# First attention of a perceiver block: who issues the key copies, what runs beside the last pair, where the second pair's scores begin

**Trace summary.** How to read it: one execution, slowest core, us unless ns; L and a number is a source line. 1 busy time by engine, 2 the same in 40 slices (tenths; PEclk the granted TensorE clock), 3 DMA queues, 4 the chain that set the end, 5 groups by cost and what they waited for, 6 DMA issues and landing times.

```text
span 732.9 us, 10906 instructions
## 1 busy us (share of the span) xinstructions
PE 606.7 (83%) x3891; PEld 392.8 (54%) x3896; DVE 480.4 (66%) x944; ACT 383.8 (52%) x668; POOL 206.2 (28%) x204
## 2 busy tenths in 40 slices
PE   7989897997897999999896956667903989779997
PEld 4355453453443455578753422225602767679997
DVE  2337766896675850269863699999499373456775
ACT  2332465776565775444553667663742323546664
POOL 1031251999700000000000002442040001068884
PEclk9999678999878995599897997777965999899999
DMA  8575707456617053080481000000000298000000
GB/s 226 86 113 64 90 5 97 64 70 87 90 19 98 9 131 83 11 277 19 118 214 45 2 0 0 0 1 0 1 0 0 94 429 366 0 1 1 2 2 16
DMA packets 31369, 53.73 MB, mean 73 GB/s; under 512 B 11090, under 2 KB 24378, under 8 KB 29122
## 3 DMA queue, kind: packets, MB, share of 16 engines
q1 hardware_dynamic: 30836, 49.11, 28.6%
q10 hardware_dynamic: 480, 3.93, 3.6%
HBM read 37.02 MB, written 1.10 MB: 52 GB/s over the span
## 4 chain that ended last, share of the span: by engine, by line
PE 57%; DVE 26%; ACT 5%; issue 4%; SPq 4%; ACTq 2%; DMA 2%; DVEq 1%; POOL 0%; POOLq 0%
PE PS L725 10%; PE PS L695 9%; PE PS L1122 7%; DVE y L1863 5%; PE PS L679 5%; DVE EB L1905 4%; PE PS L1136 3%; PE PS L992 3%; PE PS L1003 3%; DVE mxp L1644 2%; PE PS L647 2%; ACTq L1220 2%; PE PS L607 2%; DVE m L1867 1%; PE PS L880 1%
## 5 line engine op out<-in xcount | busy, mean ns | idle before, releaser
L1644 DVE TENSOR_REDUCE mxp<-PS 128x1 f32<-128x1024 f32 x128 | 153.9, 1222 | 58.3 <-PE PS L679 56.4
L1216 ACT ACTIVATE prob<-PS 128x512 f32<-128x512 f32 x256 | 141.3, 596 | 85.1 <-PE PS L695 63.7
L695 PE MATMUL PS<-qst,kst 51*128 51x256 f32 x512 | 121.7, 354 | 16.4 <-ACT prob L1216 15.4
L695 PEld LDWEIGHTS PS<-qst,kst 51*128 51x128 f32 x512 | 84.8, 220 | 91.8 <-ACT prob L1216 82.5
L679 PE MATMUL PS<-kst,qst 49*128 49x512 f32 x256 | 110.6, 511 | 6.3 <-DVE mxp L1644 6.3
L725 PE MATMUL PS<-prob,vst 128*17 128x256 f32 x1024 | 99.1, 455 | 0.0
L1587 POOL TENSOR_TENSOR AM<-AM,EB 128x4096 f32<-128x4096 f32 x4 | 35.4, 8862 | 127.4 <-ACT EB L1355 127.4
L1122 PE MATMUL PS<-z_part,gu_part 128*128 128x256 f32 x432 | 61.5, 295 | 1.0 <-POOL gu_part L1597 0.7
L1122 PEld LDWEIGHTS PS<-z_part,gu_part 128*128 128x128 f32 x432 | 56.7, 200 | 1.6 <-POOL gu_part L1597 0.7
L1863 DVE MAX8 y<-Asc 128x8 f32<-128x128 f32 x256 | 50.9, 276 | 5.7 <-ACT Asc L1330 5.7
L679 PEld LDWEIGHTS PS<-kst,qst 49*128 49x128 f32 x256 | 46.5, 205 | 13.6 <-DVE mxp L1644 11.0
(11 more groups left out here) (380 smaller groups left out, 1047.6 us busy)
## 6 DMA issues: line engine op xcount, KB each, us to landing
gup<-in_gupT_dram SPq DMA_DIRECT2D x4, 2048.0 KB, 23.6
kst<-k_hi SPq DMA_DIRECT2D x22, 256.0 KB, 8.2
down<-in_downT_dram SPq DMA_DIRECT2D x4, 1024.0 KB, 25.5
ctxT<-in_ctxT_dram SPq DMA_DIRECT2D x6, 512.0 KB, 6.7
ctxn<-in_ctx_dram SPq DMA_DIRECT2D x1, 3072.0 KB, 16.5
kst<-k_lo SPq DMA_DIRECT2D x11, 256.0 KB, 9.1
kst<-k_hi ACTq DMA_DIRECT2D x10, 256.0 KB, 8.8
ctxT<-in_ctxT_dram SPq DMA_DIRECT2D x1, 2048.0 KB, 8.6
```

The source lines that it names most:

```text
L695: last = nc.tensor.matmul(bank(4 + i % 2)[:, u * T:(u + 1) * T], kst[b:b + 51, p % STACKS, (2 * j + u) * P:(2 * j + u + 1) * P], qst[b:b + ...
L1216: nc.scalar.activation(prob[:, i % BUFS, :], bank(4 + i % 2), ACT.Exp, scale=HD ** -0.5)\
L1644: nc.vector.reduce_max(mxp[:, par, s:s + 1], PS[:, 2 * par:2 * par + 2, :].rearrange("p a b -> p (a b)"), AX).then_inc(S("s_free"), 1)
```

**Old kernel.**

| what | value |
|---|---|
| median of 3 runs | 741.91 us (731.9 to 742.01) |
| the profiled execution: its time, its span | 734.7 us, 732.9 us |
| busy: TensorE, VectorE, ScalarE | 606.7, 480.4, 383.8 us |
| chain that ended last: TensorE, VectorE, ScalarE | 57%, 26%, 5% |
| the chain's share of ScalarE's own DMA issues (L1220) | 2% |
| one exp of a slot (L1216, 128x512), 256 of them | 0.596 us |

**Task.**

```python
def _L0_xattn_ref(x, context, context_mask, Wq, Wk, Wv, Wo):
    q = (x @ Wq).reshape(B, N, HEADS, hd).transpose(0, 2, 1, 3)
    k = (context @ Wk).reshape(B, M, HEADS, hd).transpose(0, 2, 1, 3)
    v = (context @ Wv).reshape(B, M, HEADS, hd).transpose(0, 2, 1, 3)
    scores = jnp.einsum('bhid,bhjd->bhij', q, k) * scale
    max_neg = -jnp.finfo(scores.dtype).max
    scores = jnp.where(context_mask[:, None, None, :], scores, max_neg)
    attn = jax.nn.softmax(scores, axis=-1)
    out = jnp.einsum('bhij,bhjd->bhid', attn, v)
    out = out.transpose(0, 2, 1, 3).reshape(B, N, DIM)
    return out @ Wo
```

**Modification.** SyncE now issues the key copies of both heads; ScalarE issues none. Ahead of the last pair's row of maxima SyncE issues only the first part of the weights, and the other two parts behind it. `idle_scores` is new: from the slots at which no scores of a next pair are left, a score matmul whose result nobody reads runs at each slot, on the rows of the head that the slot doesn't use. The scores of the second pair's first two steps are issued inside and right behind the last value pieces (`fill_v(4, ...)`), and VectorE takes the first of their maxima ahead of the first row's split.

```diff
--- before.py
+++ after.py
@@ -538,15 +538,18 @@
                 if p >= 1:
                     sp.wait_ge(S("st_full"), 2 * SLOTS * p)
                     if p + 2 < PAIRS:
-                        load_stack(p + 2, 0)
+                        for par in range(2):
+                            load_stack(p + 2, par)
                     gather(p - 1, slice(0, 2), "o_in0")
                 if p == PAIRS - 2:
                     for n in range(STACKS):
                         sp.wait_ge(S(f"kst_in{n}"), 96 * ((PAIRS - 1 - n) // STACKS + 1))
-                    for part in range(3):
-                        load_weights(part)
+                    load_weights(0)
                 if p + 1 < PAIRS:
                     send_max(p + 1)
+                if p == PAIRS - 2:
+                    for part in (1, 2):
+                        load_weights(part)
                 if 1 <= p and p + 3 < PAIRS:
                     load_queries(p + 3)
             for part in (3, 4):
@@ -681,6 +684,12 @@
                 if u == 1:
                     last.then_inc(S("s_full"), 1)
 
+            def idle_scores(par, u):
+
+                b = 64 * par
+                nc.tensor.matmul(bank(2 * par + u), qst[b:b + 49, (PAIRS - 1) % QB, 0:P],
+                                 kst[b:b + 49, (PAIRS - 1) % STACKS, 0:512], start=True, stop=True)
+
             def scores_pair(n):
 
                 for u in range(2):
@@ -749,6 +758,8 @@
                     ahead = GS * (p + 1) + LEAD + i // 4
                     if ahead < GS * PAIRS:
                         scores_half(ahead, i % 4 // 2, i % 2)
+                    elif n + AHEAD < SLOTS * H and (p == PAIRS - 1 or i > MROW_AT):
+                        idle_scores(1 - slot_of(*divmod(n + AHEAD, 2 * SLOTS))[0], i % 2)
                     if i == MROW_AT and p + 1 < PAIRS:
                         max_row(p + 1)
 
@@ -773,9 +784,8 @@
             fill_v(3, first)
             for c in first:
                 scores_chunk(c)
-            fill_v(4, iter((None, None, "row", None)))
-            for n in range(GS, GS + 2):
-                scores_pair(n)
+            fill_v(4, iter((2 * GS, "row", 2 * GS + 1, 2 * GS + 2)))
+            scores_chunk(2 * GS + 3)
             pe.wait_ge(S("kv_high"), 2 * CH + 16)
             for n in range(AHEAD):
                 slot_t(n)
@@ -1215,9 +1225,6 @@
                     act.wait_ge(S("pv_done"), p * 32 + (i + 1))
                     nc.scalar.activation(prob[:, i % BUFS, :], bank(4 + i % 2), ACT.Exp, scale=HD ** -0.5)\
                         .then_inc(S("exp_done"), 1)
-                    if i < 3 and 1 <= p and p + 2 < PAIRS:
-                        to, frm = stack_rows(p + 2, 1)[i]
-                        act.dma_start(to.bitcast(F32), frm.bitcast(F32)).then_inc(S(f"kst_in{(p + 2) % STACKS}"), 16)
                     if i in (4, 5) and p >= 1:
                         keep_head(p - 1, i - 4)
                     if p == PAIRS - 1 and i == SLOTS + 4:
@@ -1677,11 +1684,11 @@
                 for par in range(2):
                     take_max(2 * s, s, par)
             keep_max(16)
+            dve.wait_ge(S("m_ready"), 1)
+            take_max(16, 0, 0)
             split_row(0, 0)
-            dve.wait_ge(S("m_ready"), 1)
-            for s in range(LEAD):
-                for par in range(2):
-                    take_max(16 + 2 * s, s, par)
+            for c in range(1, 2 * LEAD):
+                take_max(16 + c // 2 * 2, c // 2, c % 2)
             dve.wait_ge(S("divisors"), 1)
             for v in (sw[:, 1, :, :], sw[:, 0, 1, :]):
                 nc.vector.reciprocal(v, v).then_inc(S("divided"), 1)
```

**Estimate beforehand.** The prediction took the first attention's close alternation of ScalarE's exps with TensorE as the bound, any pause lowering TensorE's clock. Gains of 12 + 8 + 11 + 2 + 3 + 4 = 40 us, less 2 for SyncE, gave 704 us, range 686 to 722.

**Outcome.** New time over old: 0.9517, so faster.

The changed kernel took 699.0 us in the median of 10 runs (691.01 to 703.93); the kernel before, beside it, 736.56 us (727.97 to 745.06). The ratio is 0.9517 with a 95% interval of 0.9467 to 0.9566: 4.8% faster. Ratios leave disturbed executions out, so a ratio and the quotient of two medians need not agree to the last per cent.

The account below looks back on a forecast made before the run.

Parts of the forecast that it names:

- two terms for the key copies: First attention: taking key-copy issues off ScalarE gains 12 us plus about 8 us; SyncE's added issues lose 2 us.
- the pauses: First attention: ScalarE's four stops while issuing key copies into a busy queue; removing them gains 12 us.
- the slow stretches: First attention: low-clock stretches of TensorE behind ScalarE's four pauses; removing them gains about 8 us, estimated from windows.
- I subtract 2 us for SyncE: First attention: 2 us lost because SyncE issues six copies ahead of the gather and the row of maxima.
- the idle matmuls would restore 1.00: Last pair: idle matmuls on the other 64 rows restore full clock; up to 14 us, 11 counted.
- the earlier row of maxima: Last pair: sending its row of maxima earlier gains 2 us more.
- the second pair's scores among the value pieces: Start: maxima begun among the value pieces gain about 3 us, and 4 us more if the slow clock behind shortens.

**Why the forecast was right, and where not.**

The forecast was 704 us, range 686 to 722; measured were 699.0 us against 736.56 before (ratio 0.9517). Direction, size and the main cause were right; two terms for the key copies were too small and cancelled, one mechanism was wrong, and one gain doesn't show in the times.

**The main cause: ScalarE no longer stands in its DMA issues between exps.** Before, it stood four times for 12.2 us in all, once 4.32 us in one issue, and TensorE then ran at half clock: 1.73 of 5 us busy, then 39 matmuls at 0.52 instead of 57 at 1.00. The forecast took 12 us for the pauses and 8 us for the slow stretches, and took off 2 us for SyncE, 18 us in all. In the traces the second to sixth pair went from 139.5 to 122.1 us, 17.4 us less. With ScalarE's issues put back alone the 12.2 us returned and the kernel took 719.3 us in the median, 709.5 at best: 10 to 20 us. The Trainium skill (DMA: Bandwidth & Descriptors, "Issuing engines are not separate DMA queues") says that issuing on several engines saves only sequencer time, "usually small relative to the DMA itself". Here it was not small: 4.32 us of one issue, beside a median of 11.3 us to landing for ScalarE's copies of that kind, and it stood between two exps.

**The new cost was mis-sized.** The step "I subtract 2 us for SyncE" was the right kind of loss but too small, and in the wrong place. SyncE stands in the same issues (0.59 us for each of the first two copies, about 2.6 us for the fourth and fifth), and it is not the row of maxima that comes late but the keys: scores waited for the last copy four times, 3.9 us in all, and the clock fell to 0.50 behind one such wait of 1.83 us. With a kernel that leaves out most keys of the second head, and so half of the bytes of these copies, no such wait was left, and it took 687.1 us, 12 us less; 8.7 us of that lie in the second to sixth pair. So without late keys those pairs would have gained about 26 us (17.4 + 8.7, an estimate from the three traces) where the forecast had 20, and they paid about 9 where it had 2. The two errors cancelled, which is luck.

**The last pair: about the right size, wrong mechanism.** The forecast said that the clock was at 0.50 because no scores ran beside the last pair, and that the idle matmuls would restore 1.00: 11 us, and 2 us more for the earlier row of maxima. The traces gave 53.1 to 41.4 us for the last two pairs, 11.7 us. But without the idle matmuls the clock was 1.00 too (696.6 us), and with the late row back and the idle matmuls kept it was also 1.00 (699.6 us). Only with both undone it fell to 0.50, and the kernel took 709.2 us, 10 us more. The low clock began with the pause for the row; without scores beside it, it did not come back before the pair ended, although TensorE was busy 5.00 of 5 us in every window. So 11 and 2 us were not two gains to be added, but one with two causes that are each enough. The Trainium skill (TensorE: Matmul & The Clock Gate, "What's actually happening") calls the throttled state the default, which activity releases; the rows agree that there are two levels, 0.50 and 1.00 (1.2 and 2.4 GHz). That activity brings the higher one back, the last pair's windows at 0.50 with TensorE busy 5.00 of 5 us don't show. In the third pair of the changed kernel, with scores of a later pair beside it, it did come back: 0.50, then 0.89 in the next 5 us, then 1.00.

**The start was not a gain that the times show.** The forecast counted 7 us for the second pair's scores among the value pieces. The two traces seemed to bear it out (first opening 3.5 us earlier, first pair 26.4 instead of 29.6 us), but with the old start put back alone the kernel took 696.8 us, no more than 699.0. The step took an earlier opening for time gained at the end. That it opens earlier, the profiles show (second pair at 105.4 to 109.0 us in six with the new start, at 112.9 and 114.2 us in two with the old); why the times show nothing of it stays open.

**The sum.** Part by part the two traces come out close to the forecast: 17.4 us for 18 at the key copies, 11.7 for 13 in the last pair, 6.7 for 7 at the start. So the 38 us of the forecast met 37.6 us of medians. Undone one after the other the parts give less: keys back (10 to 20 us), the last pair undone (10 us) and the old start (nothing) explain 20 to 30 us. The remaining 8 to 18 us are not assigned to a part by any run; the kernel before itself spread from 728 to 745 us.

**What to carry to other kernels.**

In this kernel an issue behind other copies held its engine for up to 4.32 us, so such issues belong on an engine that nothing waits for; then ask at once when the data lands, since here the backlog stayed. Where a slow clock begins with a pause, first remove the pause: it may be worth as much as filler work. And undo parts together as well as one by one, since two parts that each suffice both look worthless when undone alone.

**What the runs showed of the hardware.**

Two waits of the same length, ahead of the last pair with its row of maxima sent late, ended differently: 1.70 us without idle matmuls and the clock at 0.50 to the end of the pair, 1.71 us with them and 1.00. Yet in the changed kernel a wait of 1.83 us in a pair with real scores was followed by 0.50; what tells these apart is not shown.

The first two 256 KB copies took 0.59 us each to issue on SyncE and the fourth and fifth about 2.6 us; on ScalarE the third took 4.32 us. What stands ahead holds an issue, more than its own size: on SyncE two copies of 4 KB behind three of 256 KB took 5.26 us to issue, as long as two of 256 KB in their place. With SyncE and ScalarE both issuing, 164 GB/s moved at a DMA share of 1.12 (kernel before, 225 to 230 us); with SyncE alone, 107 GB/s at 0.99 (changed kernel, 180 to 185 us). The windows also hold other transfers, so that is an observation and no measurement of a queue.
